# Attention in a vision tower: weighted sums taken two steps at a time, and finished within their own query group

## The edit

In a step the four score matmuls now stand together, and the step's ring entries follow them in one block. The weighted sums of steps 2m and 2m+1 are issued together at the end of step 2m+3. The last pair (steps 14 and 15) comes after the group's last ring entries and, but in the kind "logits", after the matmul that turns the row maxima; it no longer runs in the next group. ScalarE copies `ps_o` out at the end of the same group. The lists `RING` and `BANK` are as they were.

```diff
--- before.py
+++ after.py
@@ -87,7 +87,6 @@
     CENTER_FIRST = [4, 0, 1, 2, 3, 5, 6, 7, 8]
     FR = 20
     NOBODY = float(2 ** 20)
-    LAG = 3
 
 
 
@@ -726,65 +725,52 @@
 
                 first = isinstance(g, int) and g == 0
                 last_bank = None
+
+                def weigh_pair(m):
+                    for j in (2 * m, 2 * m + 1):
+                        if j == 0 and not (first and kind == "plain"):
+
+                            pe.wait_ge(oT_ready, im * G + g)
+                        weigh(t0, j, im if first else None)
+
                 for j in range(STEPS):
 
-                    if j >= LAG:
-                        lagged = (t0, j - LAG)
-                    else:
-                        lagged = None if first else (t0 - STEPS, STEPS - LAG + j)
-                    pe.wait_ge(p_ready, t0 + j - 1) if j >= 2 or not (first and kind == "plain") else None
-                    here = list(entries(kind, j))
+                    if j >= 2 or not (first and kind == "plain"):
+                        pe.wait_ge(p_ready, t0 + j - 1)
                     if j == 0:
 
                         for n in range(2):
                             pe.matmul(ps_s[:, n, :], kh[:, n * P:(n + 1) * P], q1[:, par, :], start=True, stop=False)
                         pe.wait_ge(mrow_ready, im * G + g + 1)
-                    for i in range(4):
-                        if i < 2:
-                            n = 2 * j + i
-                            dst = ps_s[:, 2 * (j % 2) + i, :]
-                            if j > 0:
-                                pe.matmul(dst, kh[:, n * P:(n + 1) * P], q1[:, par, :], start=True, stop=False)
-                            mm = pe.matmul(dst, kl[:, n * P:(n + 1) * P], q2[:, par, :], start=False, stop=True)
-                            if i == 1:
-                                mm.then_inc(s_full, 1)
-                            if i == 1 and j == 0 and -1 in BANK[kind]:
-                                bank(im, g, par, kind, -1, None)
-                                last_bank = BANK[kind][-1]
-                        elif i == 2 and lagged is not None:
-                            if j == LAG and not first:
-
-                                pe.wait_ge(oT_ready, im * G + g)
-                            weigh(*lagged, im if first else None)
-                        if i == 1 and j in BANK[kind] and not (BANK[kind][j] == "post" and kind == "plain" and first):
-                            bank(im, g, par, kind, j, last_bank)
-                            last_bank = BANK[kind][j]
-                        if i < len(here):
-                            p, what, n = here[i]
-                            ring(im, g, par, kind, base, p, what, n)
-                    for p, what, n in here[4:]:
+                    for i in range(2):
+                        n = 2 * j + i
+                        dst = ps_s[:, 2 * (j % 2) + i, :]
+                        if j > 0:
+                            pe.matmul(dst, kh[:, n * P:(n + 1) * P], q1[:, par, :], start=True, stop=False)
+                        mm = pe.matmul(dst, kl[:, n * P:(n + 1) * P], q2[:, par, :], start=False, stop=True)
+                    mm.then_inc(s_full, 1)
+                    for at in ((-1, 0) if j == 0 else (j,)):
+                        if at in BANK[kind] and not (BANK[kind][at] == "post" and kind == "plain" and first):
+                            bank(im, g, par, kind, at, last_bank)
+                            last_bank = BANK[kind][at]
+                    for p, what, n in entries(kind, j):
                         ring(im, g, par, kind, base, p, what, n)
                     if kind == "logits" and j == CHOOSE:
                         max_rows(im * G + g + 1)
-                if kind == "keys":
-
-                    here = list(entries(kind, STEPS))
-                    for i in range(2 * LAG):
-                        if i % 2 == 0:
-                            weigh(t0, STEPS - LAG + i // 2)
-                        if i < len(here):
-                            p, what, n = here[i]
-                            ring(im, g, par, kind, base, p, what, n)
+                    if j % 2 == 1 and j > 1:
+
+                        weigh_pair(j // 2 - 1)
+                if kind != "logits":
+                    for p, what, n in entries(kind, STEPS):
+                        ring(im, g, par, kind, base, p, what, n)
                 if kind not in ("last", "logits"):
                     max_rows(im * G + g + 1)
+                weigh_pair(STEPS // 2 - 1)
                 if kind == "logits":
                     for p, what, n in entries(kind, STEPS):
                         ring(im, g, par, kind, base, p, what, n)
 
             def finish(base):
-                t0 = (B * G - 1) * STEPS
-                for i in range(LAG):
-                    weigh(t0, STEPS - LAG + i)
 
                 pe.wait_ge(h_ready, B * G - 1)
                 project(B * G - 1, 1)
@@ -945,8 +931,6 @@
                     for p, what, n in entries(kind, j):
                         if what == "k":
                             take_k(im + 1, base, p, n)
-                    if j == LAG - 1 and not first:
-                        take_o(im * G + g - 1)
                     if kind == "root" and j == 8:
                         root(2 * im + 1, 0 if more else N, N + 24)
                     if kind == "logits" and j == 4:
@@ -955,12 +939,11 @@
                     for p, what, n in entries(kind, STEPS):
                         if what == "k":
                             take_k(im + 1, base, p, n)
-                    take_o(im * G + g)
                 if kind == "logits":
                     exp_logits(im - 1)
+                take_o(im * G + g)
 
             def finish(base):
-                take_o(B * G - 1)
                 root(2 * B, N + 24, 2 * N)
                 for c in range(KC):
                     take_x2(B - 1, c, base, list(range(KC)))
```

## The program it belongs to

```python
def _tower(x):                                   # x: (4, 64, 64, 64) f32
    h = tok(x)             # 3x3 filters made per pixel: (4, 4096, 64)
    h = h + attn(layernorm(h))
    return h + ffn(layernorm(h))                 # 8 experts, top 1, capacity 2560

def _L0_attn_ref(src, Wq, bq, Wk, bk, Wv, bv, Wo, bo):
    q = src @ Wq.T + bq
    k = src @ Wk.T + bk
    v = src @ Wv.T + bv
    row_mask = (q[:, :, 0] != 0) & (k[:, :, 0] != 0)
    mask = row_mask[:, :, None]
    scale = 1.0 / math.sqrt(D)
    scores = jnp.einsum('bid,bjd->bij', q, k) * scale
    scores = jnp.where(mask, scores, jnp.float32(-1000000000.0))
    prob = jax.nn.softmax(scores, axis=-1)
    prob = jnp.where(mask, prob, 0.0)
    out = jnp.einsum('bij,bjd->bid', prob, v)
    return out @ Wo.T + bo
```

## Baseline

| | before |
|---|---|
| median of 3 runs | 2262.41 us (2261.84 to 2262.99) |
| the profiled execution | 2261.11 us, span 2259.4 us |
| TensorE busy | 1851.8 us (82%) |
| VectorE busy | 1400.5 us (62%) |
| ScalarE busy | 745.0 us (33%) |
| TensorE busy, 400 to 800 us | 374.87 us of 400, granted clock 0.99 |
| TensorE waits for a maximum reduction, weight loads, 350 to 1900 us | 257.1 us in 317 waits |

### Profiler output for the unedited kernel

How to read it: one execution, slowest core, us unless ns; L and a number is a source line. 1 busy time by engine, 2 the same in 40 slices (tenths; PEclk the granted TensorE clock), 3 DMA queues, 4 the chain that set the end, 5 groups by cost and what they waited for, 6 DMA issues and landing times.

```text
span 2259.4 us, 25007 instructions
## 1 busy us (share of the span) xinstructions
PE 1851.8 (82%) x7189; PEld 924.7 (41%) x7189; DVE 1400.5 (62%) x2464; ACT 745.0 (33%) x872; POOL 429.3 (19%) x370
## 2 busy tenths in 40 slices
PE   1549999999989999998999999999999981755470
PEld 0224444445444444454444444454444441322230
DVE  3866777776667777766777776665556621554441
ACT  0023333334433333444333334444333340322130
POOL 5200000000023000000410000006000005588887
PEclk9769999999999999999999999999999995887785
DMA  4010000100000001000000000000000000223330
GB/s 137 1 38 0 1 1 0 38 0 1 19 10 13 0 0 38 1 1 19 10 6 0 0 1 1 1 20 11 0 0 0 1 22 10 44 32 33 34 29 2
DMA packets 49932, 32.48 MB, mean 14 GB/s; under 512 B 39121, under 2 KB 46667, under 8 KB 48296
## 3 DMA queue, kind: packets, MB, share of 16 engines
q1 hardware_dynamic: 20520, 19.87, 3.4%
q0 software_dynamic: 28160, 5.97, 3.1%
q10 hardware_dynamic: 1152, 5.41, 0.6%
HBM read 15.67 MB, written 20.25 MB: 16 GB/s over the span
## 4 chain that ended last, share of the span: by engine, by line
PE 54%; DVE 20%; issue 12%; POOL 9%; ACT 2%; SPq 1%; DMA 1%; DVEq 1%; POOLq 0%; ACTq 0%
PE ps_o L651 16%; PE ps_a L567 12%; POOL out L530 8%; PE ps_s L747 8%; PE ps_s L748 8%; DVE mx L1171 6%; DVE h L1161 3%; PE ps_a L573 2%; PE ps_m L663 1%; PE ps_m L606 1%; PE ps_m L659 1%; POOL slots_x L488 1%; DVE ln_q L1075 1%; DVE q L1181 1%; PE ps_a L589 1%
## 5 line engine op out<-in xcount | busy, mean ns | idle before, releaser
L939 ACT ACTIVATE p<-ps_s 128x1024 f32<-128x1024 f32 x512 | 523.5, 1023 | 990.9 <-PE ps_s L748 990.8
L1171 DVE TENSOR_REDUCE mx<-ps_a 128x1 f32<-128x512 f32 x1024 | 685.2, 688 | 237.4 <-PE ps_a L567 230.0
L651 PE MATMUL ps_o<-p,xs 128*64 128x512 f32 x2048 | 554.2, 620 | 0.0
L567 PE MATMUL ps_a<-kh,q 128*128 128x512 f32 x1024 | 438.8, 451 | 63.3 <-DVE mx L1171 44.7
L748 PE MATMUL ps_s<-q,kl 128*128 128x512 f32 x1024 | 404.8, 401 | 3.3
L747 PE MATMUL ps_s<-q,kh 128*128 128x512 f32 x960 | 403.0, 420 | 0.2 <-ACT p L939 0.2
L567 PEld LDWEIGHTS ps_a<-kh,q 128*128 128x128 f32 x1024 | 184.8, 191 | 377.3 <-DVE mx L1171 289.8
L502 POOL COPY xw_now<-xw 128x396 f32 x16 | 8.2, 513 | 1379.6 <-DVE put_at L1275 1347.3
L530 POOL DMA_INDIRECT out<-p,add_at x160 | 253.4, 1584 | 76.6 <-issue 55.6
L747 PEld LDWEIGHTS ps_s<-q,kh 128*128 128x128 f32 x960 | 181.7, 189 | 181.3 <-issue 97.8
L748 PEld LDWEIGHTS ps_s<-q,kl 128*128 128x128 f32 x1024 | 192.3, 190 | 49.8 <-DVE q L1181 15.9
(11 more groups left out here) (177 smaller groups left out, 1494.3 us busy)
## 6 DMA issues: line engine op xcount, KB each, us to landing
slots_x<-xcen ACTq DMA_DIRECT2D x8, 660.0 KB, 6.4
xcen<-slots_x SPq DMA_DIRECT2D x40, 132.0 KB, 2.1
xh<-in_x SPq DMA_DIRECT2D x8, 528.0 KB, 6.0
xc<-in_x SPq DMA_DIRECT2D x8, 512.0 KB, 8.2
out<-h SPq DMA_DIRECT2D x4, 1024.0 KB, 3.9
out<-p,add_at POOLq DMA_INDIRECT x160, 3.1
slots_x<-xw_now,put_now POOLq DMA_INDIRECT x96, 2.2
xs<-in_L_ffn_w SPq DMA_DIRECT2D x24, 64.0 KB, 2.2
```

Source lines behind the costliest of these rows:

```text
L567: pe.matmul(ps_a[:, p % 2, :], q1[:, par, qt * P:(qt + 1) * P], kh[:, kc * 512:(kc + 1) * 512], start=True, stop=True).then_inc(a_full, 1)
L651: mm = pe.matmul(ps_o[D * i:D * (i + 1), :], xs[:, 2 * j + i, :], p32[:, j % R32, i * 512:(i + 1) * 512], start=(j == 0), stop=(j == STEPS ...
L939: act.activation(p32[:, j % R32, :], ps_s[:, 2 * (j % 2):2 * (j % 2) + 2, :], ACT.Exp, scale=SCALE).then_inc(p_ready, 1)
L1171: dve.tensor_reduce(mx[:, a % QT, a // QT:a // QT + 1], ps_a[:, p % 2, :], AX.X, ALU.max).then_inc(a_used, 1)
```

## Measured

Change in run time: +10.3%.

The changed kernel takes 2495.81 us (median, 2490.54 to 2499.46) against 2262.7 us before: a ratio of 1.1028, interval 1.1013 to 1.1043. It is 10.3% slower, 233 us, and outside the predicted range. The profiled execution has a span of 2495.1 us.

What follows compares the result with a forecast made beforehand. It took TensorE's order of issue together with VectorE's reductions, coupled by two ring slots, as the bound. 2262 + 105 (block, savings counted) + 20 (borders), less about 40 (VectorE already setting the pace), gave 2345 us, range 2270 to 2410.

Steps and rivals of the forecast that it cites:

- Direction and mechanism: 512 attention steps: with two ring slots, a block's third product waits for the first reduction; slower at 0.84.
- The count: Attention groups: four to nine steps with three or more products each, 3 to 5 us lost, about 105 us over 32 groups.
- The discount: Full steps: about 40 us taken off the loss because VectorE already sets the pace in many of them.
- Switching: TensorE's weighted sums: issuing them in pairs saves 0.2 to 0.36 us a pair, 50 to 90 us over 256 pairs.
- The borders: Group borders: 0.6 us gained at the last pair, about 1.2 us lost in steps 0 to 2; 20 us lost overall.
- The way to the other side: Rival: full steps already wait for VectorE as long, block costs nothing, switching and borders save 50 us, 2212 us; faster 0.12.

Runs made afterwards that it cites:

- the own end alone: Kernel before, with only the end of the weighted sum moved into its own group and the ps_o copy to the group's end: 2291.79 us, ratio 1.0131.

## Review

### Why the prediction was wrong

The main cause of the loss is the block of ring products. With the products in a block behind the scores, and nothing else of the change, the kernel took 2528.8 us against 2263.2 us before, 265.6 us more. There are only two slots between TensorE and VectorE. In a block the third product must wait until the first reduction (0.69 us) has ended, while the weighted sum that could have filled the time stands behind it in TensorE's order. Then VectorE has nothing to do under the weighted sum and the scores. The Trainium skill says that matmuls "start and complete in program order" (PSUM — Partial Sum Buffer, Engine vs sequencer instructions); the timelines here agree, the scores and sums that are ready start 0.34 to 0.43 us after the waiting product and never ahead of it.

- **Direction and mechanism: right.** The forecast was slower at 0.84, because two slots tie the third product to the first reduction. The step of four products was worked out to end its block at 3.1 us; measured were 3.16 us. Two steps of three products were worked out at 6.8 us against 5.8 before; measured were 6.95 against 5.66.
- **The count: this is the step that failed.** The prediction put "four to nine steps with three or more" into a group and 3 to 5 us lost, 105 us in all (3.3 us a group). The lists in the kernel have seven to ten such steps in every kind of group but the last, 276 in all, 175 of them with four or more. With the prediction's own costs, 175 x 0.9 + 101 x 0.5 us lost and 236 x 0.15 us saved, that is 173 us, not 105. The measured loss was 4.5 to 10.8 us a group, and the 12 taps groups, with ten such steps each, hold 129 us of the 236.
- **The discount: it had some ground, but the miss lies on the other side.** 40 us were taken off because VectorE already sets the pace in many full steps. A full step was priced at 3.14 us before, from one that an empty step follows. Where full steps follow each other it took 3.42 us before and 4.08 in the changed kernel: 0.66 us lost and not 0.9. But VectorE also ran dry more often, its waits for products grew from 230.0 to 383.6 us, and with the discount left out and the count put right the sum would still have been 2262 + 173 + 20 = 2455 us, short by 41.
- **What the ring's entries wait for: left out.** Each entry was priced as a maximum reduction of 0.69 us. Behind a tap product VectorE has more to do: it multiplies it and adds up taps, 0.68 us each time and twice behind the last tap, before it comes back to the ring. In the step with the last tap and three maximum products TensorE waits 0.66 and 1.74 us in the changed kernel and 1.02 us before, and this step and the one ahead of it lose 3.1 us together instead of the priced 1.8. By the prediction's prices a taps group loses 7.5 us, its borders counted; measured were 10.8. Over twelve groups that is 39 us, about what the sum is short by; the other kinds, over and under, nearly cancel.
- **The clock: left out.** From the first exponential to the last TensorE stood at the lower of its two clock levels for 106 us in the changed kernel and for 32 before, most often at or right behind a wait of 1 to 4 us for VectorE; the step with the last tap and three maximum products took 8.6 to 8.7 us in seven of the twelve taps groups and 7.1 in the others. This can be at most 37 us of the loss (half of the 74 us more), and about 11 us of it (seven times 1.6) are in the 39 us of the taps groups. No run holds the clock fixed, so its share stays an estimate.
- **Switching: right in kind.** 50 to 90 us of saving were forecast for the pairs. With single weighted sums in the changed kernel it took 2558.9 us, so the pairs save 63 us there, and 0.35 us each where no ring entries stand. At most 21 of the 63 us came by way of the clock (106 us at its lower level against 148, an estimate at half the rate). But the saving hangs on the order around them: with the ring spread out, the kernel with pairs took 17 us more than the one with single sums. 9 us of these are the end of the keys groups, where the paired kernel also puts five maximum products into a block; for the rest the pairs' own sign isn't shown, and in steps of three products they saved nothing (5.66 us for two, with and without). The Trainium skill states that a change of tiling mode drains TensorE (TensorEngine Tiling (Array Packing), Key Properties). If the 64-column sums among 128-column products are such changes, as its list of configurations (128×64 beside 128×128) suggests, a saving with fewer of them agrees with it; no run here separates a drain from the other gaps at a switch.
- **The borders: right in size, partly for another reason.** 20 us of loss were forecast; the own end alone costs 28.6 us. The exponentials standing bare were to be the reason. In the plain groups they hardly counted: the own end cost 0.15 us a group there, not the forecast 0.6. Of the 24 us of the profiled execution, 14 were in the three norm groups in which VectorE also does the next image's layer norm: TensorE came sooner to a product and waited 3.76 us for it instead of 1.30. The fourth norm group, without a layer norm at its start, lost nothing. So that the size came out near is luck. That steps 0 to 2 are held up by ScalarE was not tested alone.
- **The way to the other side** held that full steps wait for VectorE as long before, so that the block costs nothing. Halving the reduction's columns took 49 us off the kernel before and 112 us off the changed one: before, one reduction was waited for in a full step that follows another, and most others lay under other matmuls.

The parts as measured: +265.6 us for the block alone, +28.6 for the sum's end in its own group alone, and -63.1 for the pairs with the other two in place, together 231 us of the 233.

### What to carry to other kernels

When a second engine empties a small ring of slots, the other work in the first engine's program order is what covers its latency: put it between the products, and count how often a third one meets a full ring before batching anything for fewer switches. Read both waits of such a pair of engines: if each waits longer for the other, the order has made them take turns. A saving of 0.35 us for a pair of steps is soon spent: the block cost 0.8 us in each step of three or four products (3.65 us against 2.83, and 4.25 against 3.42). And look at what else the second engine does between two entries of the ring: a block exposes that too.

### What the runs showed that was not expected

The block and the own end add up within 2 us (265.6 and 28.6 against 295.7 for both), but the pairs don't keep their worth: 63 us saved behind a block, nothing in steps of three products of a spread ring. The kernel with pairs in a spread ring is even 17 us slower than that with single sums, of which 9 us are five products in a block at the end of the keys groups. Moving weighted sums out of the first steps of a group cost most where VectorE, not ScalarE, was busy: TensorE's early arrival there bought nothing, and the sums had to be done later where nothing waited to be covered (49.65 to 53.54 us for the first norm group). And the granted clock fell behind such waits: one and the same step of the changed kernel took 7.1 us in five groups and 8.6 to 8.7 in seven.
